# Graph attention over gathered rows: row lists shared by four tiles instead of two, twelve neighbour slots instead of sixteen

## The diff under test

Four tiles (a quad, two pairs) now share five lists of extra neighbours, where two pairs had three each. Tiles 0 and 1 of a quad use lists 0 to 2, tiles 2 and 3 use lists 2 to 4, and list 2 is shared by both pairs. The first pair of a quad gathers five times (two first neighbours, lists 0 to 2), the second four times (two first neighbours, lists 3 and 4). Tiles are worked on in the order 0, 1, 3, 2 within a quad, and the place of an inner tile's first extra depends on the outer tile's count, which takes one more product with a vector of ones. The neighbour slots fall from 16 to 12; 16 candidates are still sorted. Rows of lists lie in a ring of three quads; the first pair writes its weighed rows to a buffer of its own, the second in place. The ELU's lower part is written to PSUM, in the bank that held the direct weights, which move to another. The test for overflow of the lists is made for four tiles.

```diff
 SLOPE = 0.2
 RING = 3
 RING2 = 4
+RINGE = 3
+RINGQ = 2
 HALVES = 4
-SLOTS = 16
+FOUND = 16
+SLOTS = 12
 DIRECT = 1
 CHUNKS = 2
-LOWS = 2
 EXTRA = SLOTS - DIRECT
 CAND = SLOTS + 1
 LISTS = DIRECT + CHUNKS
+QUAD = 4
+QUAD_LISTS = 2 * CHUNKS + 1
 ROWS = DIRECT + 1
 NOWHERE = 16384.0
...
-        places_row = sb("places_row", [P, 3 * P])
-        places = [places_row[:, (1 - i) * P:(3 - i) * P] for i in range(2)]
-        mcol = places_row[:, P:2 * P]
+        places_row = sb("places_row", [P, 5 * P])
+        places = [places_row[:, b * P:(b + 2) * P] for b in (2, 3, 0, 1)]
+        mcol = places_row[:, 2 * P:3 * P]
...
-        slot_at = [sb(f"slot_at{i}", [P, CHUNKS, EXTRA]) for i in range(2)]
-        extra_ids = sb("extra_ids", [P, PAIRS, 2 * CHUNKS - 1])
-        onehot_all = sb("onehot_all", [P, PAIRS, 2 * CHUNKS - 1, EXTRA])
+        slot_at = [sb(f"slot_at{i}", [P, CHUNKS, EXTRA]) for i in range(QUAD)]
+        extra_ids = sb("extra_ids", [P, QUADS, QUAD_LISTS])
+        onehot_all = sb("onehot_all", [P, QUADS, QUAD_LISTS, EXTRA])
...
+        def tile_of(t):
+
+            return t if t % QUAD < 2 else t ^ 1
+
+        def inner(t):
+
+            return t % 2 == 1
...
+            count(places_row[:, 2 * P:5 * P], [[1, 3 * P]], 0, 0)
+            count(places_row[:, P:2 * P], [[1, P]], P, 0)
+            count(places_row[:, 0:P], [[-1, P]], 3 * P - 1, 0)
+            count(slot_at[0][:], [[P, CHUNKS], [-1, EXTRA]], 0, 1)
+            count(slot_at[1][:], [[P, CHUNKS], [-1, EXTRA]], P, 1)
+            count(slot_at[2][:, 0, :], [[-1, EXTRA]], 3 * P - 1, -1)
+            count(slot_at[2][:, 1, :], [[-1, EXTRA]], P, 1)
+            count(slot_at[3][:], [[-P, CHUNKS], [-1, EXTRA]], P, 1)
...
+                nc.vector.tensor_copy(keys_all[:, tile_of(t), :], keys[r][:, SORTED:KEPT])
+                nc.vector.tensor_scalar(valid[r][:, 0:FOUND], keys[r][:, SORTED:KEYS], EMPTY, None, ALU.is_ge
...
-                pair, side = t // 2, t % 2
+                quad, side = tile_of(t) // QUAD, tile_of(t) % QUAD
                 firsts = spread_ids()[:, :, EXTRA:SLOTS].broadcast_to([P, CHUNKS, EXTRA])
                 step(nc.vector.tensor_tensor(onehot[r][:], slot_at[side][:], firsts, ALU.is_equal), 1)
                 step(nc.vector.tensor_tensor(picked[r][:], onehot[r][:], spread_ids()[:, :, 0:EXTRA], ALU.mult), 2)
                 step(nc.vector.tensor_reduce(tile_ids[r][:], picked[r][:], AX.X, ALU.add), 3)
-                of_tile = onehot_all[:, pair, side:side + CHUNKS, :]
+                of_tile = onehot_all[:, quad, side:side + CHUNKS, :]
                 step(nc.vector.tensor_tensor(of_tile, of_tile, onehot[r][:], ALU.add), 4)
-                ids = extra_ids[:, pair, side:side + CHUNKS]
+                ids = extra_ids[:, quad, side:side + CHUNKS]
...
-                step(nc.vector.tensor_copy(beyond[r][:, EXTRA:EXTRA + 1], p_edge[:, FIRST_AT:FIRST_AT + 1]), 1)
-                step(nc.vector.tensor_tensor(above[r][:], beyond[r][:, EXTRA:EXTRA + 1], extra_all[:, bass.ds(t, 1)], ALU.add), 2)
-                at_place = places[t % 2]
-                step(nc.vector.tensor_scalar(from_first[r][:], at_place, beyond[r][:, EXTRA:EXTRA + 1], None, ALU.is_ge), 3)
+                first = beyond[r][:, EXTRA:EXTRA + 1]
+                if inner(t):
+
+                    step(nc.vector.tensor_scalar(first, p_edge[:, FIRST_AT + 1:FIRST_AT + 2], float(P),
+                                                 p_edge[:, FIRST_AT:FIRST_AT + 1], ALU.max, ALU.add), 1)
+                else:
+                    step(nc.vector.tensor_copy(first, p_edge[:, FIRST_AT:FIRST_AT + 1]), 1)
+                step(nc.vector.tensor_tensor(above[r][:], first, extra_all[:, bass.ds(tile_of(t), 1)], ALU.add), 2)
+                at_place = places[tile_of(t) % QUAD]
...
-                nc.tensor.matmul(p_edge[:, FIRST_AT:FIRST_AT + 1], earlier[:], extra_all[:, bass.ds(t, 1)], start=True, stop=True
-                                 ).then_inc(first_ready, 1)
+                if inner(t):
+                    nc.tensor.matmul(p_edge[:, FIRST_AT + 1:FIRST_AT + 2], ones[:], extra_all[:, bass.ds(tile_of(t - 1), 1)],
+                                     start=True, stop=True)
+                nc.tensor.matmul(p_edge[:, FIRST_AT:FIRST_AT + 1], earlier[:], extra_all[:, bass.ds(tile_of(t), 1)],
+                                 start=True, stop=True).then_inc(first_ready, 1)
...
+            step(nc.vector.scalar_tensor_tensor(over, outer, float(P), within, ALU.max, ALU.add), 3)
+            step(nc.vector.tensor_scalar(over, over, -float(CHUNKS * P), 0.0, ALU.add, ALU.max), 4)
+            step(nc.vector.tensor_scalar(wide, outer, CHUNKS * P + 0.5, NOWHERE, ALU.is_gt, ALU.mult), 5)
+            step(nc.vector.tensor_tensor(over, over, wide, ALU.add), 6)
+            step(nc.vector.tensor_reduce(spilled[:, 0:QUADS], over, AX.X, ALU.add), 7)
+            of_all = spilled[:, 0:QUADS].rearrange("p (q a) -> p q a", a=1).broadcast_to([1, QUADS, QUAD])
+            step(nc.vector.scalar_tensor_tensor(listed.rearrange("p (q s) -> p q s", s=QUAD), of_all, P + 0.5,
+                                                order.rearrange("p (q s) -> p q s", s=QUAD), ALU.is_ge, ALU.add), 8)
...
-        E = [of_big(EDGES, ROW) for _ in range(RING2)]
+        E = [of_big(QUAD_LISTS, ROW) for _ in range(RINGE)]
+        W = of_big(EDGES, D)
         maps = [of_big(2, 2 * CHUNKS * P) for _ in range(RING2)]
         gone = bigf[:, used[0]:used[0] + TILES * SLOTS].rearrange("p (t j) -> p t j", j=SLOTS)
-        placed_sr, edge_w = ([of_big(EDGES, EXTRA, HEADS) for _ in range(RING2)] for _ in range(2))
+        placed_sr = [of_big(QUAD_LISTS, EXTRA, HEADS) for _ in range(RINGQ)]
+        edge_w = [of_big(EDGES, EXTRA, HEADS) for _ in range(RING2)]
         sc, sc2, pr = ([of_big(2, CAND, HEADS) for _ in range(RING2)] for _ in range(3))
         mx, den, rden = ([of_big(2, HEADS) for _ in range(RING2)] for _ in range(3))
         ew = [p_cnt[:, i * EDGES * HEADS:(i + 1) * EDGES * HEADS].rearrange("p (m h) -> p m h", m=EDGES) for i in range(RING2)]
-        direct_w = [p_pack[:, i * 2 * ROWS * HEADS:(i + 1) * 2 * ROWS * HEADS].rearrange("p (a j h) -> p a j h", a=2, j=ROWS)
-                    for i in range(RING2)]
-        low = [of_big(2, D) for _ in range(LOWS)]
+        EW_ALL = RING2 * EDGES * HEADS
+        direct_w = [p_cnt[:, EW_ALL + i * 2 * ROWS * HEADS:EW_ALL + (i + 1) * 2 * ROWS * HEADS
+                          ].rearrange("p (a j h) -> p a j h", a=2, j=ROWS) for i in range(RING2)]
+        exp_low = of_big(2, D)
+        low = p_pack[:].rearrange("p (a d) -> p a d", a=2)
...
+        def quad_no(k, r):
+            return pair_no(k, r) // 2
+
+        def second(r):
+            return r % 2
+
+        def E_of(k, r):
+            return E[quad_no(k, r) % RINGE]
+
+        def lists_of(r):
+
+            return slice(2 * second(r), 2 * second(r) + EDGES)
+
+        def new_lists(r):
+
+            return slice(EDGES, QUAD_LISTS) if second(r) else slice(0, EDGES)
+
+        def new_count(r):
+            return QUAD_LISTS - EDGES if second(r) else EDGES
+
+        def onehots(k, r, which, n):
+            return onehot_all[:, quad_no(k, r), which].rearrange("p m (j o) -> p m j o", o=1).broadcast_to([P, n, EXTRA, HEADS])
+
+        def weighed_rows(k, r):
+
+            return E_of(k, r)[:, lists_of(r), 0:D] if second(r) else W
...
         def gpsimd_attend_tiles(pool):
+            def ask(r, n, dst):
+                nc.gpsimd.indirect_dma_start(
+                    out=dst, out_offset=None, in_=row_dram[:, :],
+                    in_offset=bass.IndirectOffsetOnAxis(ap=lists[r][:, n:n + 1], axis=0),
+                    bounds_check=N - 1, oob_is_err=False).then_inc(rows_in[r], 16)
+
             def gather(k, r):
                 t = pair_no(k, r)
                 wait_alone(pool, lists_ready, t * 2 + 2)
                 if later_pair(k):
                     wait_alone(pool, mixed, t - RING2 + 1)
-                to = [G[r][:, a, j, :] for a in range(2) for j in range(1, ROWS)] + [E[r][:, m, :] for m in range(EDGES)]
-                for n, dst in enumerate(to):
-                    nc.gpsimd.indirect_dma_start(
-                        out=dst, out_offset=None, in_=row_dram[:, :],
-                        in_offset=bass.IndirectOffsetOnAxis(ap=lists[r][:, n:n + 1], axis=0),
-                        bounds_check=N - 1, oob_is_err=False).then_inc(rows_in[r], 16)
+                for a in range(2):
+                    ask(r, a, G[r][:, a, 1, :])
+                for n, m in enumerate(range(QUAD_LISTS)[new_lists(r)]):
+                    ask(r, 2 * DIRECT + n, E_of(k, r)[:, m, :])
...
-                        last = nc.tensor.matmul(of_pair(p_ext)[:, a], edges_to_rows(r, a, c), placed_sr[r][:, a + c],
+                        last = nc.tensor.matmul(of_pair(p_ext)[:, a], edges_to_rows(r, a, c), placed_sr[quad_no(k, r) % RINGQ][:, 2 * second(r) + a + c],
...
```

(128 more changed lines are left out.)

12 lines of the change are left out of this document (5 added, 7 removed).

## The program it belongs to

```python
h = jnp.maximum(_layernorm(x, axis=-1), 0.0)
x = x + _L0_gnn_ref(h, adj, w_self, w_neigh)
h = jnp.maximum(_layernorm(x, axis=-1), 0.0)
x = x + _L1_gnn_ref(h, adj, W, a_l, a_r)

def _L0_gnn_ref(node_feats, adj_matrix, w_self, w_neigh):
    s = adj_f @ node_feats[:, 0]              # zero where a row has no neighbour
    return relu(node_feats @ w_self.T + s[:, None] * sum(w_neigh, axis=1)[None, :])

def _L1_gnn_ref(H, A, W, a_l, a_r):           # 4 heads of 64
    mask = A + eye(n) > 0
    Wh = (H @ W).reshape(n, 4, 64)
    sl, sr = einsum('nhd,hd->nh', Wh, a_l), einsum('nhd,hd->nh', Wh, a_r)
    e = leaky_relu(sl[:, :, None] + sr.T[None], 0.2), -inf outside the mask
    out = einsum('nhm,mhd->nhd', softmax(e, axis=2), Wh).reshape(n, 256)
    return elu(out)
```

## The kernel as it stood

| | before |
|---|---|
| time, median of 3 runs | 971.66 us (968.53 to 979.0) |
| span of the profiled execution | 966.0 us |
| TensorE busy | 721.0 us (75%) |
| VectorE busy | 728.1 us (75%) |
| ScalarE busy | 344.3 us (36%) |
| GpSimd busy | 361.2 us (37%) |
| adj transfers, share of the chain that ended last | 59% |
| first placings of the second stage (line 1048) | at 743.42 us, and at 749.80 us after 2.28 us of waiting for gathered rows |
| HBM read and written | 308.25 MB, 17.07 MB |

### One profiled run, no edit

One profiled execution on the slowest core, in us unless ns is written; L12 is line 12 of the kernel. 1 busy time (PEld: TensorE's weight loads), 2 busy tenths in 40 slices (PEclk: granted clock), 3 DMA queues, 4 the chain that ended last, 5 costly groups with the idle time before them and its releaser, 6 DMA issues.

```text
span 966.0 us, 14091 instructions
## 1 busy us (share of the span) xinstructions
PE 721.0 (75%) x3473; PEld 464.1 (48%) x3474; DVE 728.1 (75%) x2968; ACT 344.3 (36%) x1225; POOL 361.2 (37%) x430
## 2 busy tenths in 40 slices
PE   1268878767877787777788687777872888888886
PEld 1024545444544554454455454445551656655654
DVE  6666777766777677677667677766763899999997
ACT  1022343333334334334333333433343334433442
POOL 0023233223223223322322232233234777777770
PEclk9988998998989899999879999898986899999999
DMA  9999999999999999999999999999703466666552
GB/s 296 408 424 419 418 421 425 420 423 423 418 423 423 421 421 423 420 402 414 423 399 418 416 401 417 398 423 407 310 21 107 122 172 161 167 166 171 162 162 67
DMA packets 68467, 321.98 MB, mean 333 GB/s; under 512 B 13743, under 2 KB 47628, under 8 KB 52000
## 3 DMA queue, kind: packets, MB, share of 16 engines
q1 hardware_dynamic: 44160, 293.88, 74.9%
q0 software_dynamic: 13824, 17.44, 7.7%
q10 hardware_dynamic: 10400, 9.74, 3.1%
HBM read 308.25 MB, written 17.07 MB: 337 GB/s over the span
## 4 chain that ended last, share of the span: by engine, by line
DMA 60%; DVE 18%; PE 12%; issue 6%; SPq 2%; ACT 1%; POOL 0%; ACTq 0%; POOLq 0%; DVEq 0%
DMA big<-in_adj_dram 59%; PE p_pack L694 9%; DVE big L1112 3%; DVE big L1128 2%; SPq L252 2%; DVE big L1121 2%; DVE p_cnt L1106 1%; DVE big L1079 1%; DMA x_rows<-in_x_dram 1%; ACT big L1014 1%; DVE big L1071 1%; DVE big L1075 1%; DVE big L1102 1%; DVE big L1063 1%; DVE big L1087 1%
## 5 line engine op out<-in xcount | busy, mean ns | idle before, releaser
L694 PE MATMUL p_pack<-big,pack_w 128*128 128x512 fp8e5 x1024 | 291.7, 433 | 148.0 <-DMA big<-in_adj_dram 136.0
L305 POOL DMA_INDIRECT h0g<-h_table,nbr x192 | 192.1, 1001 | 473.8 <-ACT nbr L542 371.0
L694 PEld LDWEIGHTS p_pack<-big,pack_w 128*128 128x128 fp8e5 x1024 | 100.5, 104 | 288.1 <-issue 201.9
L939 POOL DMA_INDIRECT big<-row_table,lists x160 | 159.6, 998 | 63.2 <-issue 40.2
L376 DVE MAX8 tops<-p_pack 128x8 f32<-128x256 f32 x128 | 48.9, 423 | 129.7 <-PE p_pack L694 129.5
L510 ACT ACTIVATE nbr<-keys 128x1 uint32<-128x1 f32 x64 | 13.0, 203 | 350.6 <-DVE keys L411 350.6
L657 PE MATMUL p_u<-wselfT,big 128*128 128x256 f32 x256 | 70.9, 402 | 0.0
L681 PE MATMUL p_row<-w_gat_and_heads,big 128*128 128x264 f32 x256 | 68.1, 389 | 0.6 <-ACT rows L586 0.6
L570 ACT ACTIVATE big<-x_rows,nm,rs 128x256 f32<-128x256 f32 x64 | 38.4, 600 | 62.1 <-DVE nm L482 61.6
L989 PE MATMUL p_u<-big 128*128 128x256 f32 x192 | 48.0, 393 | 14.0 <-DVE big L1112 14.0
L1014 ACT ACTIVATE big<-big 128x136 f32<-128x136 f32 x32 | 10.1, 316 | 132.6 <-DVE big L1075 132.6
(11 more groups left out here) (152 smaller groups left out, 1396.5 us busy)
## 6 DMA issues: line engine op xcount, KB each, us to landing
big<-in_adj_dram SPq DMA_DIRECT2D x128, 2048.0 KB, 18.2
row_table<-rows ACTq DMA_DIRECT2D x64, 132.0 KB, 9.5
big<-row_table SPq DMA_DIRECT2D x32, 264.0 KB, 2.9
x_rows<-in_x_dram SPq DMA_DIRECT2D x8, 1024.0 KB, 12.9
out_dram<-big SPq DMA_DIRECT2D x32, 256.0 KB, 2.7
h0g<-h_table,nbr POOLq DMA_INDIRECT x192, 6.2
big<-row_table,lists POOLq DMA_INDIRECT x160, 3.0
big<-in_L_gnn_w_self_dram ACTq DMA_DIRECT2D x1, 256.0 KB, 5.1
```

The lines of the kernel that those rows point to most:

```text
L305: nc.gpsimd.indirect_dma_start(out=h0g[r][:, j:j + 1], out_offset=None, in_=h0_dram[:, :], in_offset=bass.IndirectOffsetOnAxis(ap=nbr[r][: ...
L694: last = nc.tensor.matmul(p_pack[:], pack_w[:, block_no, :], low_bytes(n % HALVES)[:, i, :], start=(block_no == 0), stop=(block_no == BLOC ...
L939: nc.gpsimd.indirect_dma_start(out=dst, out_offset=None, in_=row_dram[:, :], in_offset=bass.IndirectOffsetOnAxis(ap=lists[r][:, n:n + 1], ...
```

## On the chip

Run time went down by 1.6%.

| | before | after |
|---|---|---|
| time, median | 970.43 us (968.53 to 979.0, 4 runs) | 955.52 us (954.94 to 958.69, 4 runs) |
| ratio | | 0.9842, 95% interval 0.9811 to 0.9874 |
| span of the profiled execution | 965.96 us | 956.94 us |
| first gather of table rows | 735.25 us | 740.82 us |
| second stage, from there to the end | 230.7 us | 216.1 us |

The kernel became 1.6% faster. The second stage alone is 14.6 us shorter in the profiles, nearly as much as the medians differ (14.9 us). The spans differ by only 9.0 us, because the two profiled executions lie apart in the first stage: an execution's time is its span and 1.8 us, so the profiled one of before lies at about 967.8 us, 2.6 under its median, and that of after at 958.69, 3.2 over its own.

What follows compares the result with a forecast made beforehand. VectorE and GpSimd together were taken to bound the last stage at about 6.5 us a pair. Savings of 11.5 us over 31 periods, 1.3 at the start and 0.3 in the drain sum to 13, giving 958.5 us, range 951 to 968.

Steps and rivals of the forecast that it cites:

- VectorE and GpSimd set the pace together: Last stage before the change: VectorE busy 48.6 of 50 us, a pair 6.51 us; five GpSimd gathers also 6.5 us.
- VectorE would be the limit after the change: Last stage: VectorE stays the limit at 6.14 us a pair, GpSimd drops to 4.5 gathers, 5.86 us.
- a pair saves 0.37 us: VectorE's chain: eight operations lose 32 elements (0.27 us), two lose 48 (0.10), together 0.37 us a pair.
- the lower part in PSUM is worth 0.03 us either way: Last stage: reading the ELU's lower part from PSUM changes the time by 0.03 us either way.
- the start gains 1.3 us: Start of the last stage: the second pair's rows come one gather earlier, 1.3 us.
- 0.3 was put: End of the last stage: the drain was to give 0.3 us.
- the first stage keeps its time: List stage before the last, paced by adjacency transfers (59% of the chain): one small extra product in every other tile fits.
- The strongest way to slower: Five lists overflow, four tiles redone densely: 1,400 us, about 2,350 us in all; slower in any way had chance 0.08.

## Afterwards

### Why the prediction was right, and which terms of its sum were off

The prediction was 958.5 us and the kernel took 955.52 us, from 970.43. Of the 3.0 us between them 1.9 are the gain, forecast as 13 us and measured as 14.9, and 1.2 are where it started: from 971.66 us, the median of three runs, where four runs give 970.43. The main cause of the gain is that two engines which both held the pair period at 6.51 us were shortened together, GpSimd by one gather in ten and VectorE by the fewer slots. With twelve slots and the old ten gathers for two pairs (the ELU's lower part in PSUM, as in the changed kernel) the kernel took 969.11 us; with nine gathers and sixteen slots 967.13 us; with both 955.52. The second stage shrank by 0.4 us, 0.7 us and 14.6 us.

**That VectorE and GpSimd set the pace together: right.** The prediction read it from VectorE at 48.6 of 50 us and from gathers spaced 1.30 us with no longer gap, five of which fill 6.51 us. With VectorE alone shortened, the period stayed at 6.51 us and VectorE waited for rows; with the gathers alone cut, it stayed at 6.53 us and GpSimd had gaps, most of them near 1.6 us and one of 2.7.

**That VectorE would be the limit after the change: right.** Weighings follow each other by 6.02 us, above GpSimd's 5.86 (4.5 gathers of 1.302), and GpSimd now has gaps beyond the usual 0.30 us, one of about 0.65 us in most spans of two pairs.

**That a pair saves 0.37 us: the term that was mis-sized.** It saves 0.49 us (6.51 to 6.02). The prediction took 1.05 ns for each element from one pair of operations, 16 elements in 165 ns and 180 in 339. That average is too low for about half of the operations on the chain. Those that went from 136 to 104 elements were to lose 33 ns each: the two reductions over the slots lost 61 (401 to 340) and 53 (380 to 327), the addition of the mask 54 (308 to 254), the subtraction of the highest 31 (300 to 269), the exponentials 27 (316 to 289), the leaky step 29 (284 to 255); those from 120 to 88 elements lost 33 (the scores of the listed rows) and 51 (the weights). Of the two from 180 to 132 elements, put at 50 each, the reduction lost 79 (471 to 392) and the selection of weights 51 (334 to 283). Together the ten lost 0.47 us where 0.37 were put, close to the 0.49 of the period. Over 31 periods the missing 0.12 us are 3.7 us.

**That the lower part in PSUM is worth 0.03 us either way: right in the duration, wrong in what it touches.** The subtraction fell from 684 to 679 ns. But a gather is held when it begins inside a VectorE operation on two inputs in SBUF: in all six kernels together 48 gathers began at least 0.06 us into such an operation and at least 0.18 us before its end, and each took 1.05 us or more. With the lower part in SBUF and twelve slots, gathers were stretched by 3.75 us in all with ten gathers for two pairs (974.53 us against 969.11 with it in PSUM, intervals that do not overlap; 3.1 us of that is in the second stage, the rest is unexplained), and by 4.18 us with nine (957.54 against 955.52, which overlap; 1.4 us in the second stage). The prediction had no term for this. In the kernel before, no gather began under this subtraction, so the move protected the gain of the shorter rhythm rather than adding one. The Trainium skill, in "SBUF — State Buffer", section "Who interferes with whom", states that a VectorE instruction with two SBUF inputs contends with a GpSimd instruction that reads SBUF, and one with at most one SBUF input does not, outside the two-port modes. The traces agree: gathers begun in the first 0.48 us of the 0.68 us subtraction take 1.08 to 1.50 us with both inputs in SBUF and 1.00 us with one in PSUM.

**That the start gains 1.3 us: it came, and 1.2 us were lost again one pair later.** From the first gather to the first weighing of listed rows went 18.1 us instead of 19.8, a gain of 1.7. But the second weighing came 7.85 us after the first, where it had been 7.15 and, with the 0.49 us that a pair saves, should have been 6.66. VectorE waited there for TensorE. The operation that takes up the scores of the listed rows, at the second pair, after and before:

```profile
765.01 0.25 DVE L1125 TENSOR_TENSOR big<-p_hT,big 128x88 f32<-128x88 f32 x1 [2.04 <-PE p_hT L1020]
```

```profile
760.23 0.28 DVE L1057 TENSOR_TENSOR big<-p_hT,big 128x120 f32<-128x120 f32 x1 [0.93 <-PE p_hT L957]
```

TensorE was still at the lower of its two clock levels, 1.2 GHz: the granted clock was 0.50 of 2.4 GHz from 757 to 761 us and 0.64 from 761 to 764 in the changed kernel, and 0.50 from 753 to 757 and 0.88 from 757 to 760 before. The first pair's mixing product took 2.79 us instead of 2.17, and 1.99 where the clock was full. A shorter VectorE gains nothing in such a stretch.

GpSimd stood still there too. The gathers go only four pairs ahead, and with 18 of them for four pairs instead of 20 it reached the end of the ring 2.6 us earlier (two gathers of 1.302), before the first pair had been mixed. The timeline of GpSimd after:

```profile
762.96 1.00 POOL L992 DMA_INDIRECT big<-row_table,lists  x1 [0.30 <-issue]
765.02 1.00 POOL L992 DMA_INDIRECT big<-row_table,lists  x1 [1.07 <-PE p_u L1052]
```

This cost VectorE little: its one wait for rows between the first weighing and 781 us was 0.17 us, and the next four weighings came 6.01 to 6.02 us apart. Some 1.1 us more were lost in the last ten periods, two of which took 6.38 and 6.34 us; the first of these has a gap in the gathers that is put down to no engine:

```profile
893.49 1.06 POOL L992 DMA_INDIRECT big<-row_table,lists  x1 [2.22 <-issue]
```

The two other kernels with nine gathers for two pairs have such a gap near there (2.42 and 2.70 us), those with ten have none; its cause, and whether it holds VectorE up, stay open. From the first to the last weighing the stage so gained 12.9 us (202.0 to 189.1), not 31 times 0.49, which is 15.2. The second stage gained 1.7 us at its start, 12.9 in its pairs and under 0.1 at the end (0.3 was put): 14.6 us, where the prediction put 13. It came that near because the pair's saving, put too low, and these losses, for which the sum had no term, partly cancel.

**That the first stage keeps its time: not contradicted, and shown only by subtraction.** The medians fell by 14.9 us and the second stage by 14.6. The two profiled executions differ by 5.6 us in the first stage: the last adjacency transfer ended at 704.3 us before and 706.7 after, and the drain behind it took 31.0 and 34.1 us. Part of that is TensorE's clock: the last table product took 1.13 us in the one and 1.99 us in the other, and the last eight products of the packing 1.98 and 3.59. The granted clock was 0.94 of the full 2.4 GHz from 680 to 710 us before and 0.86 after, and 0.71 from 710 to 750 us in both, so both mix the two levels, 1.2 and 2.4 GHz, in different places. The rest of the 5.6 us is not explained.

**The strongest way to slower, an overflow of five lists for four tiles, did not happen.** The second stage begins 2.6 us after the last rows are issued, and no instruction of the dense path stands ahead of it in the timeline.

### What to carry to other kernels

When two engines are each filled for the whole period, shortening one of them is worth almost nothing here (0.4 and 0.7 us of the second stage), and both together 14.6: read the gaps of every engine, not only the chain, before a change to one is put down as useless. Price a removed element from operations of the same kind: reductions lost 1.6 to 1.9 ns an element here where two other operations of 16 and 180 elements suggested 1.05. Look at where the inputs of a long VectorE operation lie whenever GpSimd issues gathers beside it, because a new rhythm can bring together starts that never met.

### What was not expected of the hardware

The issue of a gather on GpSimd has a part of fixed length behind the collision. In the kernel with twelve slots, ten gathers and the lower part in SBUF, the 27 stretched gathers began 0.06 to 0.48 us into a VectorE operation with both inputs in SBUF, and all ended 0.86 to 0.88 us after that operation's end. An undisturbed one takes 1.00 us, so it seems to read its list 0.12 to 0.14 us after its start; that is worked out from these ends, not seen. It fits that in the kernel before 28 gathers began under the 0.34 us placing of the sources' scores, both inputs in SBUF, within its last 0.12 us, and none was stretched: in the one at 868.11 us the placing ended 0.08 us after the gather's start. In the kernel with sixteen slots and nine gathers the very first gather, at 735.00 us, began 0.62 us into a 1.22 us operation of VectorE with both inputs in SBUF, took 1.48 us and again ended 0.88 us after it. A gather that comes at the very start of such an operation is mostly not held, and the operation is lengthened instead: with twelve slots, ten gathers and the lower part in PSUM, six gathers began 0.02 to 0.05 us into the subtraction of the highest score and took 1.00 us, and the subtraction took 0.32 to 0.34 us instead of 0.27. The page of the profile warns that spans on GpSimd are rough; but behind the gather that took 1.30 us the next one began 1.61 us after its start, where 1.30 us is usual, which shows the same delay.
